# Layer 2 of a recommendation model's MLP in 512-column matmuls, and its transposes moved into the next chunk's layer 0

## The edit

For the first three chunks, layer 2 is made in matmuls of 512 columns into one accumulator (`layer2_wide`). The two accumulators change roles with each chunk, so that the next chunk's layer 0 starts in the other one. Both pairs of layer 2's transposes (`turn2`) now stand within the next chunk's layer 0: the first behind k tile 0, the second behind k tile 1. ScalarE's two `layer2_out` stand between its three casts of pairs in the same way. The last chunk keeps layer 2 in two halves.

```diff
         def acc_of(c, half):
-            return acc[half]
+            return acc[(c + half) % 2]
+
+        def layer2_at(c, half):
+
+            return acc_of(c, half if c == CHUNKS - 1 else 0)
...
# ScalarE
                 pairs_hi(c, 0)
+                if c > 0:
+                    layer2_out(c - 1, 0)
                 pairs_hi(c, 1)
                 if c > 0:
                     layer2_out(c - 1, 1)
...
                 split_hi(1, c, 1)
-                layer2_out(c, 0)
+                if end:
+                    layer2_out(c, 0)
...
# VectorE, copy_out
-                    nc.vector.tensor_tensor(y_evac[:, 0, cols], acc_of(c, half)[:, cols], bias2[:, cols],
+                    nc.vector.tensor_tensor(y_evac[:, 0, cols], layer2_at(c, half)[:, cols], bias2[:, cols],
...
# TensorE
+            def layer2_wide(c, ks, lo_ready=None):
+
+                for k in ks:
+                    if c == 0:
+                        pe.wait_ge(s_wl, 2 * (UPPER + k // 2 + 1))
+                    src, at = k // 4, slice((k % 4) * P, (k % 4 + 1) * P)
+                    ins = product(acc_of(c, 0)[:], yh[:, src, at], yl[:, src, at], w2h[:, k, :], w2l[:, k, :],
+                                  k == 0, k == T1 // P - 1, lo_ready)
+                    lo_ready = None
+                if ks[-1] == T1 // P - 1:
+                    ins.then_inc(s_l[2], 2)
...
                 layer0(c, 0, 0)
                 if c > 0:
+                    turn2(c - 1, 0)
+                layer0(c, 0, 1)
+                if c > 0:
                     turn2(c - 1, 1)
-                layer0(c, 0, 1)
                 layer0(c, 0, 2, end=True)
...
                     dots_of(c + 1, 1)
+                if not end:
+                    layer2_wide(c, range(0, 2), hi_ready(1, c, 0))
+                    turn(1, c, 1)
+                    layer2_wide(c, range(2, 4))
+                    layer2_wide(c, range(4, 8), hi_ready(1, c, 1))
+                    return
                 layer2(c, 0, range(0, 2), hi_ready(1, c, 0))
```

## The program it belongs to

```python
bot_out = mlp(dense_x, [bw0, bw1, bw2], [bb0, bb1, bb2])              # 13 -> 512 -> 256 -> 128
gathered = stack([emb[t][sparse_x[:, t]] for t in range(26)], axis=1)
features = concatenate([bot_out[:, None, :], gathered], axis=1)       # 512 x 27 x 128
Z = einsum('bnd,bmd->bnm', features, features)
x = concatenate([bot_out, Z[:, LI, LJ]], axis=1)                      # 512 x 479
y = mlp(x, [tw0, tw1, tw2, tw3, tw4], [tb0, ..., tb4])                # 479 -> 1024 -> 1024 -> 512 -> 256 -> 1
# every layer of mlp: x = relu(x @ W + b)
```

## The kernel as it stood

| What | Value |
|---|---|
| time, median of 3 (lowest, highest) | 188.17 us (188.08, 189.76) |
| the profiled execution: its own time, its span | 186.68 us, 184.8 us |
| PE (TensorE matmuls) busy | 171.0 us, 93% of the span |
| DVE (VectorE) busy | 82.3 us, 45% |
| ACT (ScalarE) busy | 66.3 us, 36% |
| chain that ended last, PE's share | 64% |
| TensorE's granted clock | 9 of 9 in all 40 slices (full speed, 2.4 GHz) |
| PE idle before layer 0, tile 2, of the second chunk (starts 86.86) | 1.23 us, until ScalarE's cast of the pairs |
| PE idle before layer 0, tile 0, of the third chunk (starts 119.71) | 0.62 us, until ScalarE's cast of the pairs |

### Profiler output for the unedited kernel

One profiled execution on the slowest core, in us unless ns is written; L12 is line 12 of the kernel. 1 busy time (PEld: TensorE's weight loads), 2 busy tenths in 40 slices (PEclk: granted clock), 3 DMA queues, 4 the chain that ended last, 5 costly groups with the idle time before them and its releaser, 6 DMA issues.

```text
span 184.8 us, 3059 instructions
## 1 busy us (share of the span) xinstructions
PE 171.0 (93%) x1226; PEld 134.7 (73%) x1226; DVE 82.3 (45%) x177; ACT 66.3 (36%) x103; POOL 100.7 (54%) x112
## 2 busy tenths in 40 slices
PE   1999999889599899997999999899999999999993
PEld 1335568568367697895788989887898898788892
DVE  2305595945165529753450246153505535411422
ACT  0577764654143438313132253112504513110201
POOL 2877876778777777786677577868772000000000
PEclk9999999999999999999999999999999999999999
DMA  3999962334499724353122144422222120000000
GB/s 94 364 310 386 389 232 58 91 64 90 82 308 377 255 58 91 73 102 67 35 53 46 43 94 83 96 50 58 47 57 67 23 44 14 4 0 0 0 0 4
DMA packets 10123, 19.91 MB, mean 108 GB/s; under 512 B 5639, under 2 KB 5771, under 8 KB 9981
## 3 DMA queue, kind: packets, MB, share of 16 engines
q1 hardware_dynamic: 6636, 12.89, 21.8%
q0 software_dynamic: 3328, 6.82, 16.5%
q10 hardware_dynamic: 144, 0.00, 0.0%
HBM read 18.26 MB, written 1.44 MB: 107 GB/s over the span
## 4 chain that ended last, share of the span: by engine, by line
PE 64%; POOL 14%; DMA 9%; issue 6%; DVE 2%; SPq 2%; ACT 1%; DVEq 0%; POOLq 0%; ACTq 0%
POOL rows L420 14%; PE acc L808 11%; PE acc L812 11%; PE acc L809 10%; PE feat L779 6%; PE turned L953 5%; PE feat L763 5%; DMA pairs<-pair_scratch 3%; PE turned L890 3%; DMA pair_scratch<-dots 2%; PE feat L790 2%; DMA rows<-in_emb,index 2%; PE acc L947 2%; PE feat L947 2%; PE acc L838 2%
## 5 line engine op out<-in xcount | busy, mean ns | idle before, releaser
L420 POOL DMA_INDIRECT rows<-in_emb,index x104 | 99.5, 957 | 39.5 <-issue 28.7
L808 PE MATMUL acc<-w1h,y_split 128*128 128x512 f32 x64 | 27.3, 427 | 0.0
L812 PE MATMUL acc<-w1h,y_split 128*128 128x512 f32 x64 | 25.6, 400 | 0.0
L809 PE MATMUL acc<-w1l,y_split 128*128 128x512 f32 x64 | 25.0, 391 | 0.0
L457 ACT ACTIVATE y_split<-turned 128x512 fp32r<-128x512 f32 x16 | 9.7, 607 | 34.7 <-PE turned L890 34.7
L444 ACT COPY featT<-feat 128x512 f32<-128x512 f32 x16 | 17.5, 1092 | 10.6 <-PE feat L763 10.5
L651 DVE SCALAR_TENSOR_TENSOR y_split<-turned,y_split 128x512 fp32r<-128x512 f32 x16 | 11.1, 692 | 18.6 <-ACT y_split L457 18.6
L808 PE MATMUL acc<-w2h,y_split 128*128 128x256 f32 x64 | 18.9, 295 | 0.0
L812 PE MATMUL acc<-w2h,y_split 128*128 128x256 f32 x64 | 18.0, 282 | 0.0
L809 PE MATMUL acc<-w2l,y_split 128*128 128x256 f32 x64 | 17.9, 279 | 0.0
L763 PE MATMUL feat<-ident,rows 128*128 128x128 f32 x104 | 15.3, 276 | 1.8 <-DMA rows<-in_emb,index 1.6
(11 more groups left out here) (109 smaller groups left out, 272.8 us busy)
## 6 DMA issues: line engine op xcount, KB each, us to landing
w1r<-in_w SPq DMA_DIRECT2D x8, 512.0 KB, 14.0
w2r<-in_w SPq DMA_DIRECT2D x4, 512.0 KB, 6.8
rows<-in_emb,index POOLq DMA_INDIRECT x104, 2.9
w0r<-in_w_pairs SPq DMA_DIRECT2D x3, 512.0 KB, 8.0
top<-in_top_rows SPq DMA_DIRECT2D x1, 1024.0 KB, 13.8
pair_scratch<-dots SPq DMA_DIRECT2D x8, 104.0 KB, 2.3
pair_scratch<-dots SPq DMA_DIRECT2D x8, 71.5 KB
v<-in_bw SPq DMA_DIRECT2D x1, 512.0 KB, 3.9
```

What stands on the lines that cost most here:

```text
L420: pool.indirect_dma_start(rows[:, i, :], None, table, bass.IndirectOffsetOnAxis(ap=index[:, c, i:i + 1], axis=0)).then_inc(s_gather[LOTS * ...
L808: nc.tensor.matmul(dst, ah, wh, start=first, stop=False)
L809: nc.tensor.matmul(dst, ah, wl, start=False, stop=False)
L812: return nc.tensor.matmul(dst, al, wh, start=False, stop=end)
```

## Measured

Run time went up by 3.0%.

The changed kernel took 193.97 us (median of ten, 191.55 to 195.97) beside 188.08 us for the kernel before (185.86 to 189.76): ratio 1.0298, interval 1.024 to 1.0357. The ratio leaves out disturbed executions, some of which are in the medians. In a second comparison it took 191.94 us beside 187.25 us: 1.0236, interval 1.0141 to 1.0331. The prediction was 192.1 us, range 190.4 to 193.6.

The account below looks back on a forecast made before the run. TensorE, busy 93% of the span, was taken as the bound, held up at a chunk's start by ScalarE's cast of the pairs. Boundary terms and VectorE's copy summed to +3.9 us, giving 192.1 us, range 190.4 to 193.6.

Parts of the forecast that it names:

- two round trips: At a chunk boundary, transposes, high part, cast, next tile run twice unfilled: first transposes to tile 2 takes 2.8 us against 1.04.
- What the change removes is small: In layer 2, 24 wide matmuls take what 48 narrow ones took, to within some 0.1 us a chunk.
- The sum at the boundaries: The costs into the second, third and fourth chunks, with VectorE's copy, were summed to +3.9 us.
- +0.4 us into the second chunk: At this boundary tile 2's pairs were late anyway (1.23 us idle), which hides most of the added trip: +0.4 us.
- +1.8 into the third: Layer 2's earlier end is lost here, since TensorE already waits for the pairs, so the full 1.8 us is added.
- +1.7 into the fourth: At this boundary the added trip costs 1.8 us, less 0.1 us for layer 2.
- VectorE's copy: VectorE's copy of layer 2 now also stands ahead of tile 0's low part, costing about 0.1 us.
- The 0.62 us wait for pairs: Into the third chunk TensorE was idle 0.62 us before the change, so layer 2's earlier end would be lost.
- the shorter layer 2: Into the fourth chunk, layer 2's earlier end was to take 0.1 us off the added 1.8 us.
- the boundaries' sum is the whole difference: Past the boundaries each chunk follows TensorE's own order, so nothing gives the +3.9 us back; no other term was added.

## Afterwards

### Why the prediction had the cause right and the time too low

**The main cause was named, and holds.** The forecast said that moving layer 2's high parts between ScalarE's casts of the pairs makes two round trips from TensorE through ScalarE and back at every boundary between chunks (transposes, high part, cast, next tile of layer 0), with nothing left to fill them. In the trace of the changed kernel each trip takes 1.04 to 1.05 us at the last boundary, and TensorE stands idle for 0.66 us of each trip. In the trace of the changed kernel tile 0 to tile 2 of layer 0 takes 3.70, 3.71 and 3.71 us at the three boundaries, against 3.14, 1.84 and 1.85 us before. With ScalarE's and VectorE's lists alone reordered, so that the casts come first, the kernel took 186.41 us, 0.9972 of the one before (0.9927 to 1.0018), although TensorE's list was unchanged. So these unfilled trips are the main cause of the slowdown: 3.72 of the 5.0 us that the traced span grew by lie at the three boundaries. With the two trips put into the kernel before, and layer 2 left in 256-column matmuls, it took 192.68 us, 1.0237 of it (1.013 to 1.0345).

**The rule behind it.** The casts of the pairs were ready to run: in the kernel with the casts first, tile 1's cast started at 152.70, ahead of the transposes at 153.10. What delayed them was only a place in a list behind an operation that waited for TensorE. The Trainium skill, page "Trainium Architecture — The Big Picture", section "Inside one NeuronCore", says that each engine has its own instruction stream and that they meet only through semaphores. The traces agree: ScalarE sat idle for 1.28 to 1.29 us ahead of each high part at the three boundaries of the changed kernel, with the next cast behind it in the list.

**What the change removes is small, as forecast.** In the changed kernel 512-column matmuls start 0.23 us apart, 256-column ones 0.12 us apart. The Trainium skill, page "TensorE: Matmul & The Clock Gate", section "Back-to-back issue gap", gives N / 2.4 + 2.5 ns for the isolated gap at full clock, by its formula 216 ns for 512 columns and 109 ns for 256; the measured distances are some 10 ns longer, and as nearly proportional to the columns. For a sustained stream of pairs of weight load and matmul, which these are, the same section gives about 131 ns at 512 columns; this trace shows 0.23 us. With wide layer 2 and a single trip (both pairs of transposes side by side, the casts of tiles 0 and 1 ahead of both high parts) the kernel took 186.96 us, 1.001 of before (0.9956 to 1.0063): the wide matmuls bring nothing that can be measured.

**The sum at the boundaries was right, its terms less so.** The forecast had +0.4 us into the second chunk, +1.8 into the third and +1.7 into the fourth, with some 0.1 us for VectorE's copy, which add up to 4.0 us; it wrote 3.9. The copy's 0.1 us was not seen: tile 0's first matmul to the transposes behind it took 0.81 us into the fourth chunk before (153.35 to 154.16) and after (156.51 to 157.32). The trace shows +0.44, +1.12 and +2.16: 3.72 us; a second trace of the same kernel shows 3.59. Into the third chunk the extra trip cost 1.87 us, but layer 2 to tile 0 was 0.75 us shorter (6.46 against 7.21). The 0.62 us wait for pairs there, which the forecast took as lasting, did not last: it was 0.25 us in the changed kernel. In the trace of the kernel before the copies of the dot products began 0.63 us after the last product (112.57 to 113.20), those of the changed kernel 0.12 us after it (114.34 to 114.46). Why, the profile does not show. Into the fourth chunk the forecast credited the shorter layer 2 with 0.1 us; in its place TensorE arrived early and waited 0.52 us for the pairs, and layer 2 to tile 0 became 0.30 us longer (6.87 against 6.57).

**The step that failed is the last one: that the boundaries' sum is the whole difference.** The forecast put everything outside the boundaries at nothing. That gave 192.1 us, 1.021 of the kernel before; measured were 193.97 us (+5.9 over the kernel before beside it, ratio 1.0298) and, in the second comparison, 191.94 us (+4.7, ratio 1.0236), with 3.6 to 3.7 us of it at the boundaries. The runs show two things in its place.

First, the stretch ahead of the first layer 2. In the trace of the changed kernel, 1.32 us of the 5.0 us of added span lie there, where both kernels do the same work: TensorE waited 1.72 us for embedding rows against 0.46 us before. The stretch ended at 76.95 us before and at 78.27 and 77.74 us in two traces of the changed kernel; in the kernel with the casts first it ended at 76.96 us, with wide layer 2 and one trip at 78.08 us, with two trips and 256-column matmuls at 79.88 us, and with matmuls added to fill the trips at 76.69 us. It does not go with the number of trips. A range whose upper end left 1.5 us over the sum was too narrow for a stretch that moves by 3.2 us between traces.

Second, the granted clock, which the forecast left out. Each recorded execution has a mean granted clock. Of 16 executions of the changed kernel, the seven at 0.990 or more took 190.06 to 192.70 us, and the nine at 0.982 to 0.989 took 192.82 to 195.97 us. So the median of 193.97 us is one of executions with a lowered clock. Of the 26 executions of the kernel before that were recorded beside the experiments, nine were at 0.978 to 0.988, with a median of 187.45 us, against 187.08 us for the other 17. At 0.999 or more the changed kernel took 190.06, 190.77 and 191.70 us and the kernel before 186.96 us (median of nine): with the middle one of the three, that is 3.8 us more, about what the boundaries cost. These are only three executions, from two comparisons, and a mean does not say where the clock was low: in the trace of the kernel with wide layer 2 and a single trip, with a mean of 0.986 and a time of 187.02 us, it was low from 50 to 54 us and again behind 183 us, when the work was nearly over.

**What stays open.** Why the changed kernel ran more often at a lowered clock than the kernel before, and lost more by it, is not known: none of its executions below 0.991 was traced. That idle time in the trips lowers TensorE's clock was tested once: with matmuls added to fill the trips the kernel took 191.26 us, 1.0249 of before (1.0165 to 1.0332), the unfilled one beside it 1.0236 (1.0141 to 1.0331). That shows no gain, but three of the four filled executions were at 0.997 or more and only one of the four unfilled ones, so it does not exclude the idea. Both traces show the full clock at all three boundaries. Nor is it known why the wait for embedding rows differs between traces.

### What to carry to other kernels

When a step is moved to another place in one engine's list, follow it through every engine that answers it: here an operation that waits for TensorE, put ahead of casts that were ready, cost two unfilled trips at each of three boundaries, and putting the ready work first took the cost away. Ask of each wait what the waiting engine could have run instead. Splitting transposes around a tile made two unfilled trips of 1.04 us while the casts stood behind the high parts, and cost nothing once the casts stood first; side by side the transposes made one trip of 1.32 us, which the second transposes and a tile's matmuls (0.7 us) nearly filled. And an expected gain from wider matmuls should be checked by the distance between starts first: here it went from 0.12 to 0.23 us for twice the columns, and there was next to no gain. Last, a term that is put at nothing belongs in the range: here the wait for embedding rows and the granted clock moved the time by more than the room that the range left.

### What the runs showed of the hardware

TensorE's clock fell in some executions and not in others at the same place. In the second trace of the changed kernel the first layer 0 began at 49.67 us after 1.94 us of idle time, and the granted clock was 0.55 from 50 to 53 us, a mixture of full speed (2.4 GHz) and half (1.2 GHz). In the kernel with wide layer 2 and one trip the same matmul started after 1.95 us of idle time, and the clock was lowered there too (in the rows below: start and end; length; busy us of PE, PEld, DVE, ACT and POOL; granted clock; DMA share; GB/s):

```profile
50.00:53.00 3.00, 3.00 (x8) 1.93 (x7) 0.58 (x2) 1.67 (x3) 2.29 (x3) 0.53 0.85 248
```

That kernel still took 187.02 us, as long as the kernel before. In the kernel before an idle time of 1.85 us at the same matmul left the clock at 1.00, and so did 1.64 to 1.81 us in the four other traces. In the kernel with two trips and 256-column matmuls in layer 2 it fell after a wait of 2.21 us for embedding rows (ended 74.83 us), with the same columns:

```profile
74.00:77.00 3.00, 2.17 (x11) 1.34 (x13) 0.98 (x3) 0.14 (x1) 1.62 (x3) 0.84 0.24 50
77.00:80.00 3.00, 3.00 (x65) 2.94 (x65) 0.62 (x1) 0.00 (x0) 1.56 (x2) 0.60 0.31 63
80.00:83.00 3.00, 3.00 (x26) 3.00 (x27) 2.83 (x7) 1.59 (x3) 2.16 (x3) 1.00 0.36 67
```

and the dot products of its timeline that ran then show the price, 3.12 us,

```profile
76.83 3.12 PE L793 MATMUL feat<-featT 128*59 128x54 f32 x64
```

against 1.94 us for the same 64 at the full clock in the timeline of the changed kernel:

```profile
76.40 1.94 PE L797 MATMUL feat<-featT 128*59 128x54 f32 x64
```

The Trainium skill, page "TensorE: Matmul & The Clock Gate", section "What's actually happening", says that the throttled state is the default and that activity releases it; the traces agree so far that all three of these falls followed a wait. The idle times of 0.66 us in the trips lowered the clock in none of the traces.
